# An audio tower's query stage: LayerNorm roots from Ln and Exp instead of Sqrt, one step later on the scalar engine

## The edit

The square root on ScalarE becomes a logarithm and then an exponential with scale -0.5, which gives the reciprocal root at once; the reciprocal on VectorE goes and one Newton step (three operations, by the helper `newton` that other stages use) stays. The table set that holds both functions is loaded by name ahead of the stage's first activation, as an earlier stage of the kernel does. `ROOT` goes from step 3 to step 4: ScalarE's root stands one step behind the statistics; VectorE's normalisation stays at step 5.

```diff
-NEWTON = 5
-def rstd_newton(link, dve, ve, rs, tmp):
-    link(dve.reciprocal(rs, rs))
-    link(dve.tensor_tensor(tmp, rs, rs, ALU.mult))
-    link(dve.tensor_tensor(tmp, tmp, ve, ALU.mult))
-    link(dve.tensor_scalar(tmp, tmp, -0.5, 1.5, ALU.mult, ALU.add))
-    link(dve.tensor_tensor(rs, rs, tmp, ALU.mult))
...
 def newton(link, dve, ve, rs, tmp):
     link(dve.scalar_tensor_tensor(out=tmp, in0=rs, scalar=-0.5, in1=rs, op0=ALU.mult, op1=ALU.mult))
     link(dve.tensor_tensor(tmp, tmp, ve, ALU.mult))
     link(dve.scalar_tensor_tensor(out=rs, in0=tmp, scalar=1.5, in1=rs, op0=ALU.add, op1=ALU.mult))
...
-    ADD, STATS, ROOT, NORM, TURN, CHOOSE, RANK, SLOT = 2, 3, 3, 5, 6, 14, 16, 17
+    ADD, STATS, ROOT, NORM, TURN, CHOOSE, RANK, SLOT = 2, 3, 4, 5, 6, 14, 16, 17
...
             def root(s):
                 act.wait_ge(var_done, s + 1)
-                a.activation(rs[:], ve[:], ACT.Sqrt).then_inc(sqrt_done, 1)
+                a.activation(rs[:], ve[:], ACT.Ln).then_inc(ln_done, 1)
+                act.wait_ge(ln_done, s + 1)
+                a.activation(rs[:], rs[:], ACT.Exp, scale=-0.5).then_inc(root_done, 1)
...
+            a.preload_act_table_set("natural_log_exp_and_others")
             act.wait_ge(tables, 10)
...
             def normalise(s):
-                dve.wait_ge(sqrt_done, s + 1)
-                rstd_newton(link, v, ve[:], rs[:], tmp[:])
+                dve.wait_ge(root_done, s + 1)
+                newton(link, v, ve[:], rs[:], tmp[:])
```

More of the change, by code:

```diff
@@ L1579, in attend_phase @@
         var_done = sem("var_done")
-        sqrt_done = sem("sqrt_done")
+        ln_done = sem("ln_done")
+        root_done = sem("root_done")
         xn_done = sem("xn_done")
```

## The computation

```python
h = tok(x)                                   # (8, 375, 512): layer norm, 8 experts, top 2
h = h + attn(_layernorm(h))                  # linear attention, 16 query heads, 4 kv heads
h = h + ffn(_layernorm(h))                   # 8 experts, top 2, and a shared one
def _layernorm(x, eps=1e-05):
    return (x - mean(x)) / sqrt(var(x) + eps)
def attn(x):
    q, k, v = x @ Wq.T + bq, x @ Wk.T + bk, x @ Wv.T + bv
    sq, sk = elu(q) + 1, elu(k) + 1
    kv = einsum('bhsd,bhse->bhde', sk, v)
    out = einsum('bhsd,bhde->bhse', sq, kv) / (einsum('bhsd,bhd->bhs', sq, sk.sum(2)) + 1e-6)
    return out.reshape(b, s, 2048) @ Wo.T
```

## The kernel as it stood

| what | before |
|---|---|
| time, median of 3 (lowest to highest) | 2271.0 us (2267.7 to 2272.4) |
| time of the profiled execution | 2269.64 us |
| its span | 2268.0 us |
| query stage, 700 to 1456 us: TensorE busy | 739.05 of 756.00 us, granted clock 0.99 |
| waits of TensorE for q_at (L1899), 700 to 1500 us | 10.9 us in 10 waits, longest 1.4 |
| one wait of TensorE at the tail of the stage, for the normalised rows (L1929) | 11.9 us |
| table loads on ScalarE at L1830 (the root) and L1814 (the Exp) | 8 and 7, 1283 ns each |
| ScalarE idle ahead of the root, for q_ve (L1922) | 27.8 us in 8 waits |
| granted clock around the seven ends of a sequence: 796 to 820, 890 to 915, 983 to 1008, 1077 to 1102, 1170 to 1195, 1263 to 1288, 1357 to 1382 us | 0.93, 0.93, 1.00, 1.00, 1.00, 0.93, 1.00 |
| granted clock in a stretch between two ends (820 to 886 us), TensorE busy | 1.00, 66.00 of 66.00 us |
| root at L1830; each VectorE operation of L88, L89 and L92 | 205 ns; 161 to 166 ns |

### Its profile

How to read it: one execution, slowest core, us unless ns; L and a number is a source line. 1 busy time by engine, 2 the same in 40 slices (tenths; PEclk the granted TensorE clock), 3 DMA queues, 4 the chain that set the end, 5 groups by cost and what they waited for, 6 DMA issues and landing times. The chain is left out here.

```text
span 2268.0 us, 35081 instructions
## 1 busy us (share of the span) xinstructions
PE 1983.6 (87%) x12074; PEld 1798.5 (79%) x12074; DVE 1257.3 (55%) x2856; ACT 975.8 (43%) x1866; POOL 389.5 (17%) x459
## 2 busy tenths in 40 slices
PE   4764999269997999999999999668799999979998
PEld 3653899157876988989889898557699999978998
DVE  5664555488845556465554555433566666644433
ACT  4762666134434434343343434221466666642111
POOL 0244332323100001010110101110221112212510
PEclk9875999679998999999999999879799999999999
DMA  6662665646424323231432312271776777739651
GB/s 187 182 123 68 190 183 162 175 149 201 157 106 147 108 85 58 69 72 35 86 57 69 72 35 49 48 172 32 247 234 228 239 244 242 235 136 253 185 154 37
DMA packets 150033, 312.29 MB, mean 138 GB/s; under 512 B 39456, under 2 KB 48192, under 8 KB 149898
## 3 DMA queue, kind: packets, MB, share of 16 engines
q1 hardware_dynamic: 103506, 218.51, 32.4%
q0 software_dynamic: 35040, 59.24, 10.6%
q10 hardware_dynamic: 11352, 32.76, 5.1%
HBM read 210.63 MB, written 99.62 MB: 137 GB/s over the span
## 5 line engine op out<-in xcount | busy, mean ns | idle before, releaser
L1811 ACT ACTIVATE q_ex<-q_qp,q_minus 128x376 f32<-128x376 f32 x128 | 73.2, 572 | 334.7 <-PE q_qp L80 334.7
L1884 DVE SCALAR_TENSOR_TENSOR q_sq<-q_qp,q_more,q_ex 128x376 f32<-128x376 f32 x128 | 77.9, 608 | 247.3 <-ACT q_ex L1814 247.1
L78 PE MATMUL ex_gu<-ex_x_hi,ex_w_hi 128*128 128x256 f32 x744 | 211.0, 284 | 3.8 <-issue 3.8
L80 PE MATMUL ex_gu<-ex_x_hi,ex_w_lo 128*128 128x256 f32 x744 | 211.1, 284 | 0.0
L79 PE MATMUL ex_gu<-ex_x_lo,ex_w_hi 128*128 128x256 f32 x744 | 210.3, 283 | 0.0
L78 PE MATMUL q_qp<-q_x_hi,q_wq_hi 128*128 128x376 f32 x512 | 171.7, 335 | 17.5 <-DMA q_kv_lo<-kv_lo 16.9
L79 PE MATMUL q_qp<-q_x_lo,q_wq_hi 128*128 128x376 f32 x512 | 171.6, 335 | 0.0
L80 PE MATMUL q_qp<-q_x_hi,q_wq_lo 128*128 128x376 f32 x512 | 171.6, 335 | 0.0
L78 PE MATMUL q_wp<-q_wo_hi,q_a_hi 128*125 128x512 f32 x384 | 164.1, 427 | 0.0
L79 PE MATMUL q_wp<-q_wo_lo,q_a_hi 128*125 128x512 f32 x384 | 153.3, 399 | 0.0
L80 PE MATMUL q_wp<-q_wo_hi,q_a_lo 128*125 128x512 f32 x384 | 152.5, 397 | 0.0
(11 more groups left out here) (421 smaller groups left out, 5909.1 us busy)
## 6 DMA issues: line engine op xcount, KB each, us to landing
ex_w_raw<-ffn_w SPq DMA_DIRECT2D x31, 1408.0 KB
ex_w_raw<-ffn_w SPq DMA_DIRECT2D x31, 512.0 KB
y<-ex_y ACTq DMA_DIRECT2D x31, 512.0 KB
tok_y<-te_y SPq DMA_DIRECT2D x27, 512.0 KB
tr_raw<-tok_w ACTq DMA_DIRECT2D x18, 448.0 KB, 6.9
xT_hi<-kv_x_hi SPq DMA_DIRECT2D x8, 752.0 KB
xT_lo<-kv_x_lo SPq DMA_DIRECT2D x8, 752.0 KB
q_x_hi<-xT_hi SPq DMA_DIRECT2D x8, 752.0 KB
```

The source lines that it names most:

```text
L78: eng.matmul(out, w_hi, x_hi, start=first, stop=False)
L80: return eng.matmul(out, w_lo, x_hi, start=False, stop=last)
L1811: a.activation(ex[:, z, :], qp[:, z, 0:BN], ACT.Relu, bias=minus[:, h:h + 1], scale=-1.0).then_inc(neg_done, 1)
L1884: v.scalar_tensor_tensor(out=sq[:], in0=qp[:, z, 0:BN], scalar=more[:, h:h + 1], in1=ex[:, z, :], op0=ALU.add, op1=ALU.max).then_inc(sq_do ...
```

## Timing with the edit

Change in run time: -0.76%.

| | before | after |
|---|---|---|
| median (lowest to highest) | 2270.22 us (2266.02 to 2272.4), 5 runs | 2250.8 us (2244.54 to 2256.74), 5 runs |
| ratio | | 0.9924, 95% interval 0.9901 to 0.9947 |
| profiled execution, its span | 2269.64, 2268.0 us | 2256.74, 2255.1 us |
| first to last variance of the query stage, profiled execution | 653.9 us | 637.7 us |

What follows compares the result with a forecast made beforehand. The prediction took TensorE to bound the query stage. Waits of 9.7 us and clock dips of 5.2 us should go, 14.9 us together, giving 2256 us, with a range of 2250 to 2264 us.

Steps and rivals of the forecast that it cites:

- The main cause: Behind each of seven sequences, ScalarE's 2.91 us variance wait and 1.28 us table load make TensorE wait 1.38 us for the division.
- Where the slack is: At a sequence end, maximum from about 801.8, division near 804.6, TensorE's queries until about 805.5: 0.9 us to spare.
- The size of the stops: TensorE's seven waits for the division at sequence ends, 9.7 us of 10.9 us, should go.
- The clock: TensorE's granted clock falls at three of seven sequence ends, 1.75 us each, 5.2 us together; the falls should go.
- the two small VectorE operations: VectorE loses two small operations of 0.16 us for each sequence, claimed to be off the path.
- The way to the other side: Clock dips elsewhere; table loads between Ln, Relu and Exp, 31 us, partly exposed: 2280 us; slower by over 0.2%, chance 0.03.

## Review

### Why the prediction was right

**The main cause.** ScalarE's list was held at each sequence end: first for the variance (2.91 us), then by a table load of 1.28 us between the next head's Relu and its Exp. The division came late, and TensorE, which bounds the stage, stood still for 1.38 us. The change took that away at seven ends, and the kernel went from 2270.22 to 2250.8 us. Between the first and the last variance the stage went from 653.9 to 637.7 us. Waits of TensorE for the division in that stretch fell from 10.5 to 0.7 us, 9.8 us; the windows in which the granted clock was below 1.00 (three of seven ends) add up to 5.1 us before and none after. Together 14.9 us of the 16.2 us; how the rest comes about stands under the third point. With two more loads put in front of the root, TensorE's stop grew from 1.38 to 4.39 us and the kernel took 2297.86 us against 2266.54 us, which shows that what holds ScalarE there is on the path.

**Where the slack is.** The prediction said that the maximum would start at about 801.8, when the variance is done, and that the division would be there near 804.6, 0.9 us before TensorE has run out of queries. The maximum started at 801.96 and the division ended at 804.58; TensorE took up the attention at 805.84, straight behind its last query matmul. When TensorE waited for the division, it started 0.14 us behind it (807.00 to 807.14 before), so the spare time was about 1.1 us.

**The size of the stops.** They were priced at 9.7 us by their idle time, seven times that of the first stop. The seven lasted 1.35 to 1.44 us, 9.85 us together, and each costs a little more than its idle time. Before, the last query matmul and the first attention matmul started 1.71 us apart:

```profile
805.43 0.33 PE L80 MATMUL q_qp<-q_x_hi,q_wq_lo 128*128 128x376 f32 x1
807.14 0.30 PE L78 MATMUL q_op<-q_kv_hi,q_q_hi 128*125 128x130 f32 x1 [1.38 <-DVE q_at L1899]
```

After, the same two are 0.17 us apart (805.67 and 805.84). The stop cost 1.54 us and not 1.38 us, since idle time is counted from a matmul's end at 0.33 us, while the next one usually starts after 0.17 us. With 0.16 us more for each the seven stops come to 11.0 us, and with 5.1 us for the clock 16.1 us of the 16.2 us are accounted for. So this term of the sum, 9.7 us, was 1.3 us too small.

**The clock.** The forecast took 5.2 us for three falls of the clock, and that they would go with the stops. Behind the sequence ends they did, in both traces of the changed kernel. The same kernel's second trace has one fall at 1430 us worth 1.7 us, so the clock's part varies from execution to execution. How far it varies in the kernel before, of which there is one trace, is not known, and that it had just three falls to lose is in part luck. In the whole kernel the gain was 19.4 us in the first comparison and 14.3 us (2266.54 to 2252.22 us) in the second, with the changed kernel run again beside the kernel before; the forecast of 14.9 us lies within both intervals. The median of 2250.8 us lies only 0.8 us above the lower end of the range of 2250 to 2264 us. The changed kernel's five times run from 2244.54 to 2256.74 us, so that it fell inside owes something to chance, and the forecast is borne out better by the stage (14.9 us against 16.2 us) than by the whole time.

**Which part did it.** The prediction did not share the gain out between the parts. Moving the root one step and leaving Sqrt gave 5.4 us in the stage (2260.4 us in all): the wait for the division went, but the load in front of the next Exp delayed VectorE by 1.28 us, the two small operations that were still there by 0.41 us, and TensorE stopped 1.31 us at each end for the normalised rows. Ln and Exp with the root left in its place gave 10.4 us (2255.44 us): stops of 0.33 us remained. Only both together leave none. In the kernel after, the normalisation ends at 812.22 (810.76 + 1.46), and TensorE takes its rows at 812.56:

```profile
810.76 1.46 DVE L1921 TENSOR_SCALAR q_room<-q_room,q_mv,q_rs 125x512 f32<-125x512 f32 x3
812.56 0.48 PE L1749 MATMUL q_fp<-q_ident,q_room 125*128 125x125 f32 x3
```

When TensorE waited for these rows, it started 0.14 us behind them (811.86 to 812.00 with the root moved and Sqrt left), so about 0.2 us is spare. The prediction called the two small VectorE operations that go off the path. By this estimate they are not quite: their 0.41 us would have made a stop of about 0.2 us at each end. No run has the change with these two operations left in.

**The way to the other side.** It was that the compiler would put table loads between Ln, Relu and Exp (2280 us). There is no such load. The Trainium skill's page "ScalarE: Activation LUTs", section "Table sets: the hidden batching unit", says that one set holds both ln and exp and that relu is in every set; the trace agrees, with no load from the first head to the last; the one preload stands ahead of them, inside a wait.

### What to carry to other kernels

In a software-pipelined list, look at what an off-path engine waits for ahead of the work that the bounding engine needs next, and put a consumer one step behind its producer where the result is not urgent. Two functions of different table sets cost a load at each change, and where it lands matters more than how many there are: the first load ran inside a wait and was free, the second stood between Relu and Exp and was paid in full. When one stop is taken away, check the next consumer down the same engine's list, for the delay may only come out there.

### What the runs showed of the hardware

A stop of TensorE of 1.3 to 1.4 us is sometimes followed by a lower granted clock and sometimes not: in the kernel before it fell at three of seven ends, with the root moved alone (stops of 1.31 us) at none of seven, with the functions changed alone (0.31 to 0.38 us) at none of seven, with two more loads (4.36 to 4.43 us) at all seven, at three of them while TensorE still stood. The length of the stop does not decide it: before, the clock fell behind stops of 1.38, 1.35 and 1.44 us and stayed at 1.00 behind four of 1.41 to 1.43 us. Shorter stops can be followed by a fall too. All six traces have a pair of about 0.65 and 0.62 us, 2.1 us apart, near the last head; in two of them the clock then fell, for 1.7 us lost each time. Where it fell, it went to the lower of the two levels (1.2 of 2.4 GHz, 0.50 in the window from 810 to 815 us of the kernel with two more loads). Why these places and not the others is left open.

A table load costs 1.28 us and nothing beside it here. In the kernel before, Relu and Exp start 1.87 us apart:

```profile
801.96 0.56 ACT L1811 ACTIVATE q_ex<-q_qp,q_minus 128x376 f32<-128x376 f32 x1
802.53 1.28 ACT L1814 ACT_TABLE_LOAD   x1
803.83 0.52 ACT L1814 ACTIVATE q_ex<-q_ex 128x376 f32<-128x376 f32 x1
```

Without a load they are 0.61 us apart in the kernel after (800.60 and 801.21): the load takes 1.26 us. The Trainium skill's page "ScalarE: Activation LUTs", section "What ACT_TABLE_LOAD costs", gives 1283 ns for the load, which the trace agrees with, and about 1380 ns more for a drain at each change of sets, which it does not show; the measurement decides.
